# Expert tiles of a mixture-of-experts layer: rows loaded by a transposing DMA, the two weight halves in one wide matmul and a sum on VectorE

### What is the reference?

```python
def _L0_ffn_ref(hidden_states, router_w, ...):       # 160 experts, top 8, inner width 64
    ...
    h1 = jax.nn.silu(jnp.einsum('th,eih->eti', x, w_gate))
    h1w = h1 * combine.T[:, :, None]
    routed = jnp.einsum('eti,ehi->th', h1w, w_down)
    ...
x = x + 0.5 * _L0_ffn_ref(_layernorm(x), ...)        # first expert stage
x = x + _L0_attn_ref(_layernorm(x), ...)
x = x + 0.5 * _L0_ffn_ref(_layernorm(x), ...)        # second expert stage
... # the second layer has no experts
```

### What was edited?

The load of a group becomes a transposing DMA that writes the turned rows straight to SBUF, so that TensorE's eight transposes and ScalarE's copy are gone. The gate's high-by-high and high-by-low products become one matmul of 128 columns; the low-by-high product of 64 columns is added onto the first half in PSUM, and VectorE adds the two halves into a new SBUF buffer, which tanh and gating read. The turned high and low halves of the hidden values get banks of their own; ScalarE copies the high ones, VectorE the low ones. The registers for the gate of group i+1 and the down step of i-3 are loaded ahead of other matmuls instead of just before their own. The loops of ScalarE and VectorE are ordered anew.

```diff
-    xg_load = xg.rearrange("(g t p) d -> g p t d", p=P, t=XG)
+    xg_load = xg.rearrange("(g n) d -> g n d", n=XG * P)
...
-        xe = carve(arena, 0, XLD * XG * 2 * D, F16).rearrange("p (i t d) -> p i t d", i=XLD, t=XG)
-        xeT = carve(arena, 8192, 2 * 2 * XG * P, F16).rearrange("p (i h n) -> p i h n", i=2, h=2)
+        xeT = carve(arena, 0, XLD * 2 * XG * P, F16).rearrange("p (i h n) -> p i h n", i=XLD, h=2)
+        hs = carve(arena, 30720, 2 * XG * INTER).rearrange("p (i t n) -> p i t n", i=2, t=XG)
...
-                            sp.wait_ge(xe_turned, g - XLD + 1)
-                        sp.dma_start(xe[:, i % XLD, :, :], xg_load[i]).then_inc(xe_in[i % XLD], 16)
+                            sp.wait_ge(hid_full, g - XLD + 1)
+                        sp.dma_start_transpose(xeT[:, i % XLD, :, :], xg_load[i]).then_inc(xe_in[i % XLD], 16)
...
-                def rows(i):
+                def gate(i, experts_in):
                     g = l * XGROUPS + i
                     pe.wait_ge(xe_in[i % XLD], 16 * (g // XLD + 1))
                     if g >= 2:
-                        pe.wait_ge(xeT_ready, g - 1)
-                    dst = e_x[g % 2][:, :].bitcast(F16)
-                    for h in range(2):
-                        for t in range(XG):
-                            c = (h * XG + t) * P
-                            mm = nc.tensor.transpose(dst[:, c:c + P], xe[:, i % XLD, t, h * D:(h + 1) * D], c16("ident"))
-                    mm.then_inc(xe_turned, 1)
-
-                def gate(i):
-                    g = l * XGROUPS + i
-                    pe.wait_ge(xeT_ready, g + 1)
-                    if g >= 2:
-                        pe.wait_ge(hu_ready, g - 1)
+                        pe.wait_ge(hs_ready, g - 1)
                     w = wg[:, :, :, :].rearrange("p e h n -> p (e h n)")
-                    for t, e in enumerate(experts_of(i)):
-                        dst = e_g[g % 2][:, t * INTER:(t + 1) * INTER]
-                        xh, xl = [xeT[:, g % 2, h, t * P:(t + 1) * P] for h in range(2)]
-                        nc.tensor.matmul(dst, xh, w[:, bass.ds(e, INTER)], start=(t == 0), stop=False, skip_group_check=True)
-                        nc.tensor.matmul(dst, xl, w[:, bass.ds(e, INTER)], start=False, stop=False, skip_group_check=True)
-                        mm = nc.tensor.matmul(dst, xh, w[:, bass.ds(e + INTER, INTER)], start=False, stop=True,
-                                              skip_group_check=True)
+                    for t, e in enumerate(experts_in):
+                        xh, xl = [xeT[:, i % XLD, h, t * P:(t + 1) * P] for h in range(2)]
+                        nc.tensor.matmul(e_g[g % 2][:, t * P:(t + 1) * P], xh, w[:, bass.ds(e, P)], start=(t == 0), stop=False,
+                                         skip_group_check=True)
+                        mm = nc.tensor.matmul(e_g[g % 2][:, t * P:t * P + INTER], xl, w[:, bass.ds(e, INTER)], start=False,
+                                              stop=True, skip_group_check=True)
                     mm.then_inc(hid_full, 1)
...
                 def turn_h(i):
                     g = l * XGROUPS + i
-                    pe.wait_ge(hh_ready, g + 1)
-                    pe.wait_ge(hl_ready, g + 1)
-                    if g >= 2:
-                        pe.wait_ge(hT_ready, g - 1)
-                    dst = e_h[g % 2][:, :].bitcast(F16)
-                    for h, src in enumerate((hh, hl)):
+                    for dst, src, made, copied, done in ((e_hh, hh, hh_ready, hTh_ready, hh_turned),
+                                                         (e_hl, hl, hl_ready, hTl_ready, hl_turned)):
+                        pe.wait_ge(made, g + 1)
+                        if g >= 2:
+                            pe.wait_ge(copied, g - 1)
                         for t in range(XG):
-                            c = (h * XG + t) * P
-                            mm = nc.tensor.transpose(dst[:, c:c + P], src[:, g % 2, t, :, :].rearrange("p c n -> p (c n)"),
-                                                     c16("ident"))
-                    mm.then_inc(h_turned, 1)
-
-                def down(i):
+                            mm = nc.tensor.transpose(dst[g % 2][:, :].bitcast(F16)[:, t * P:(t + 1) * P],
+                                                     src[:, g % 2, t, :, :].rearrange("p c n -> p (c n)"), c16("ident"))
+                        mm.then_inc(done, 1)
...
+                to_gate = experts_of(0)
                 for i in range(XGROUPS + 3):
                     if i < XGROUPS:
-                        rows(i)
-                    if 0 <= i - 1 < XGROUPS:
-                        gate(i - 1)
+                        gate(i, to_gate)
+                    if i >= 3:
+                        to_down = experts_of(i - 3)
                     if 0 <= i - 2 < XGROUPS:
                         turn_h(i - 2)
-                    if 0 <= i - 3 < XGROUPS:
-                        down(i - 3)
+                    if i + 1 < XGROUPS:
+                        to_gate = experts_of(i + 1)
+                    if i >= 3:
+                        down(i - 3, to_down)
...
-                def copy_rows(i):
-                    g = l * XGROUPS + i
-                    act.wait_ge(xe_turned, g + 1)
-                    if g >= 2:
-                        act.wait_ge(hid_full, g - 1)
-                    nc.scalar.copy(xeT[:, g % 2, :, :].rearrange("p h n -> p (h n)"),
-                                   e_x[g % 2][:, :].bitcast(F16)).then_inc(xeT_ready, 1)
-
                 def tanh(i):
                     g = l * XGROUPS + i
-                    act.wait_ge(hid_full, g + 1)
+                    act.wait_ge(hs_ready, g + 1)
                     if g >= 2:
                         act.wait_ge(hu_ready, g - 1)
-                    nc.scalar.activation(th[:, g % 2, :, :].rearrange("p t n -> p (t n)"), e_g[g % 2][:, 0:XG * INTER],
-                                         ACT.Tanh, scale=0.5).then_inc(th_ready, 1)
+                    nc.scalar.activation(th[:, g % 2, :, :], hs[:, g % 2, :, :], ACT.Tanh, scale=0.5).then_inc(th_ready, 1)
...
+                def copy_high(i):
+                    g = l * XGROUPS + i
+                    act.wait_ge(hh_turned, g + 1)
+                    if g >= 2:
+                        act.wait_ge(y_full, g - 1)
+                    nc.scalar.copy(hT[:, g % 2, 0, :], e_hh[g % 2][:, :].bitcast(F16)[:, 0:XG * P]).then_inc(hTh_ready, 1)
...
                 for i in range(XGROUPS + 4):
                     if i < XGROUPS:
-                        copy_rows(i)
-                    if 0 <= i - 1 < XGROUPS:
-                        tanh(i - 1)
+                        tanh(i)
                     if 0 <= i - 4 < XGROUPS:
                         copy_y(i - 4)
-                    if 0 <= i - 1 < XGROUPS:
-                        high(i - 1)
+                    if i < XGROUPS:
+                        high(i)
+                    if 0 <= i - 2 < XGROUPS:
+                        copy_high(i - 2)
...
+                def add_low_weights(i):
+                    g = l * XGROUPS + i
+                    dve.wait_ge(hid_full, g + 1)
+                    if g >= 2:
+                        dve.wait_ge(th_ready, g - 1)
+                        dve.wait_ge(hu_ready, g - 1)
+                    halves = e_g[g % 2][:, :].rearrange("p (t h n) -> p t h n", t=XG, h=2)
+                    nc.vector.tensor_reduce(hs[:, g % 2, :, :], halves.rearrange("p t h n -> p t n h"), AX.X, ALU.add
+                                            ).then_inc(hs_ready, 1)
+
                 def gated(i):
                     g = l * XGROUPS + i
                     dve.wait_ge(th_ready, g + 1)
+                    dve.wait_ge(hs_ready, g + 1)
                     if g >= 2:
                         dve.wait_ge(hh_ready, g - 1)
-                    nc.vector.scalar_tensor_tensor(
-                        out=hu[:, g % 2, :, :].rearrange("p t n -> p (t n)"),
-                        in0=th[:, g % 2, :, :].rearrange("p t n -> p (t n)"), scalar=1.0,
-                        in1=e_g[g % 2][:, 0:XG * INTER], op0=ALU.add, op1=ALU.mult).then_inc(hu_ready, 1)
+                        dve.wait_ge(hl_ready, g - 1)
+                    nc.vector.scalar_tensor_tensor(out=hu[:, g % 2, :, :], in0=th[:, g % 2, :, :], scalar=1.0,
+                                                   in1=hs[:, g % 2, :, :], op0=ALU.add, op1=ALU.mult).then_inc(hu_ready, 1)
...
-                def copy_h(i):
+                def copy_low(i):
                     g = l * XGROUPS + i
-                    dve.wait_ge(h_turned, g + 1)
+                    dve.wait_ge(hl_turned, g + 1)
                     if g >= 2:
                         dve.wait_ge(y_full, g - 1)
-                    nc.vector.tensor_copy(hT[:, g % 2, :, :].rearrange("p h n -> p (h n)"),
-                                          e_h[g % 2][:, :].bitcast(F16)).then_inc(hT_ready, 1)
-
```

(52 more changed lines are left out.)

### What did one profiled run look like?

How to read it: one execution, slowest core, us unless ns; L and a number is a source line. 1 busy time by engine, 2 the same in 40 slices (tenths; PEclk the granted TensorE clock), 3 DMA queues, 4 the chain that set the end, 5 groups by cost and what they waited for, 6 DMA issues and landing times.

```text
span 2831.6 us, 53481 instructions
## 1 busy us (share of the span) xinstructions
PE 2011.9 (71%) x18866; PEld 1301.9 (46%) x18866; DVE 1597.4 (56%) x4907; ACT 1325.0 (47%) x2217; POOL 1033.6 (37%) x1041
## 2 busy tenths in 40 slices
PE   1221229999289788888971799934488898888897
PEld 1111127777045444445441677732255555555554
DVE  5878736665255867686675456633454454453443
ACT  1121128888145444445530688832155444445443
POOL 4777750000755567662347000045542232210000
PEclk9555559999579989889985899975587777777788
DMA  9442226665211111110011566631110010000000
GB/s 374 180 162 84 67 82 187 188 188 165 54 40 39 40 44 49 47 42 18 26 33 50 161 185 187 187 109 38 42 29 21 23 27 20 23 12 1 5 5 8
DMA packets 271196, 229.71 MB, mean 81 GB/s; under 512 B 24416, under 2 KB 245728, under 8 KB 269280
## 3 DMA queue, kind: packets, MB, share of 16 engines
q1 hardware_dynamic: 238176, 159.12, 18.3%
q0 software_dynamic: 32768, 67.17, 8.3%
HBM read 108.76 MB, written 117.44 MB: 80 GB/s over the span
## 4 chain that ended last, share of the span: by engine, by line
PE 55%; DVE 18%; POOL 12%; issue 11%; ACT 2%; DMA 1%; DVEq 0%; SPq 0%; ACTq 0%; POOLq 0%
POOL xg L501 11%; PE bank L665 5%; PE bank L653 4%; PE two_k L637 4%; PE bank L693 4%; PE two_k L639 3%; PE two_q L625 3%; PE bank L822 3%; PE bank L911 3%; PE bank L899 3%; PE bank L887 3%; PE two_q L751 3%; DVE nmax L1427 3%; PE two_k L783 3%; DVE rarea L1298 2%
## 5 line engine op out<-in xcount | busy, mean ns | idle before, releaser
L518 POOL DMA_INDIRECT yk<-yg,idx_all x512 | 488.7, 955 | 824.5 <-DVE xs_all L1393 366.6
L501 POOL DMA_INDIRECT xg<-rarea,idx_all x512 | 528.6, 1032 | 326.7 <-DVE idx_all L1291 173.3
L1427 DVE TENSOR_REDUCE nmax<-two_q 128x4 f32<-128x1024 f32 (+1 forms) x256 | 262.0, 1023 | 279.5 <-PE two_q L759 276.2
L1102 ACT ACTIVATE arena<-two_k 128x1024 f32<-128x1024 f32 (+1 forms) x256 | 220.9, 863 | 301.7 <-PE two_k L801 300.2
L1015 ACT COPY arena<-two_q 128x1024 f16<-128x1024 f16 x208 | 210.3, 1012 | 134.2 <-PE two_q L625 121.6
L542 PE MATMUL bank<-con,xn 128*128 128x128 f32 x128 | 28.6, 365 | 312.8 <-ACT xn L976 257.5
L1344 DVE SCALAR_TENSOR_TENSOR arena<-arena,two_k 128x256 f32<-128x256 f32 x208 | 87.7, 422 | 287.9 <-ACT arena L1023 287.9
L976 ACT ACTIVATE xn<-xs_all,ln 128x128 f32<-128x128 f32 x128 | 52.5, 482 | 272.0 <-DVE ln L1209 272.0
L625 PE MATMUL two_q<-con,arena 128*128 128x128 f16 x1664 | 129.2, 222 | 69.7 <-DMA arena<-xg 69.7
L637 PE MATMUL two_k<-wg,arena 128*128 x832 | 167.1, 202 | 10.6 <-issue 4.0
L693 PE MATMUL bank<-xT,parx 128*128 128x512 f32 x224 | 158.8, 799 | 21.4 <-DVEq L1483 10.5
(11 more groups left out here) (170 smaller groups left out, 4467.9 us busy)
## 6 DMA issues: line engine op xcount, KB each, us to landing
arena<-xg SPq DMA_DIRECT2D x208, 256.0 KB, 3.0
yg<-arena SPq DMA_DIRECT2D x208, 256.0 KB, 2.5
xg<-yk SPq DMA_DIRECT2D x52, 512.0 KB, 13.5
arena<-wdown SPq DMA_DIRECT2D x8, 1280.0 KB, 6.2
xg<-rarea,idx_all POOLq DMA_INDIRECT x512
yk<-yg,idx_all POOLq DMA_INDIRECT x512
arena<-wgate SPq DMA_DIRECT2D x4, 1280.0 KB, 17.3
xs_all<-x SPq DMA_DIRECT2D x8, 256.0 KB, 9.0
```

Source lines behind the costliest of these rows:

```text
L501: nc.gpsimd.indirect_dma_start(xg, bass.IndirectOffsetOnAxis(idx_all[:, b, c:c + 1], 0), xrow[:, b % 2, t, :], None).then_inc(scattered[b ...
L518: nc.gpsimd.indirect_dma_start(yk[:, n % YBUF, k, :], None, yg, bass.IndirectOffsetOnAxis(idx_all[:, s, c:c + 1], 0)).then_inc(gathered[n ...
L1102: nc.scalar.activation(pbuf[:, i:i + 2, 0:COLS[a]], two_k[:, :, 0:COLS[a]], ACT.Exp).then_inc(exp_done, 1)
L1427: nc.vector.tensor_reduce(nmax[:, k % 2, c:c + 64].rearrange("p (j c) -> p j c", j=2)[:, :, 0:QT], two_q[:, :, :].rearrange("p j (t k) -> ...
```

### What were the times without the change?

| what | value |
|---|---|
| time, median of 3 | 2832.9 us (2832.58 to 2835.34) |
| profiled execution | 2833.7 us, span 2831.6 us |
| TensorE matmuls, busy | 2011.9 us (71%) |
| VectorE, busy | 1597.4 us (56%) |
| ScalarE, busy | 1325.0 us (47%) |
| GpSimd, busy | 1033.6 us (37%) |
| output stores of the expert stages | 208, issued between 418.6 and 1871.6 us |

### What happened to the run time?

Change in run time: +0.57%.

The changed kernel takes 2849.8 us (2848.74 to 2852.52, four runs) against 2834.1 us in the runs beside it: a ratio of 1.0057, 95% interval 1.004 to 1.0075, 15.7 us slower. In the runs of the experiments the executions of each kernel that ran ten times or more, the one of before too, fall on two levels some 38 us apart, and the profiles of before and after are both of the upper one, so kernels are compared by the rows of their expert stages and not by medians alone.

A forecast was written before the change was run, and what follows sets the result against it. TensorE was taken to bound the kernel at 2.84 us a group; afterwards a VectorE-ordered cycle of 2.85 us, with small additions 2.91, gives 208 x 0.07 = 15 us more: 2848 us, range 2824 to 2960.

The forecast's parts named there:

- What bounded the kernel before: Expert stages before the change: TensorE, 97% busy at full clock, 36 matmuls a group, 2.84 us each group.
- The freed TensorE time buys nothing: Expert stages: 24 matmuls a group leave TensorE about 0.9 us to spare, with no gain in time.
- The cycle: Expert group: sum, tanh, gating, high half, low half in succession, next sum behind this low half; 2.85 us.
- the one for tanh: Expert group: tanh from SBUF, or a late copy, may add a few hundredths, making 2.91 us.
- The output copy: Expert group: this copy hides beside gating; a late copy may add a few hundredths of a us.
- The product 208 x 0.07 = 15 us: Two expert stages of 104 groups: 208 periods, each 0.07 us longer, make 15 us more.
- The transposing load as a risk: Expert group's load: no row prices it; if slow on the DMA engines, some 155 us more in all.
- Three times the engine time: Expert group's load: its 256 KB, transposed, might occupy the DMA engines three times as long.
- the forecast's 3.6 us a group: Expert stages: DMA engines' need per group if the transposing load occupied them three times as long.
- The lower clock as a risk: Expert stages: a lower clock on the less busy TensorE would lean the range upward; no size given.
- A faster kernel through shorter tanh and gating: Expert group: each 0.08 us less from SBUF, cycle 2.69 us, about 2802 us; faster by over 0.2%: 0.15.

### Why was the prediction right?

The kernel became 15.7 us slower (2849.8 us, ratio 1.0057), close to the 2848 us forecast. The main cause is the order of VectorE's work in the expert stages: the sum of the two weight halves stands in front of tanh, gating, high half and low half of its own group and behind the low half of the group before, so that the five run one after another on two engines and, group after group, close into a ring. Moving the sum alone, one group earlier and ahead of the low half, took the kernel from 2849.8 to 2759.5 us and a group from 2.886 to 2.48 us, with the same instructions.

- **What bounded the kernel before.** The prediction took 2.84 us a group from a count of matmuls, TensorE being 97% busy. The starts of the low halves give 2.825 and 2.836 us in the two stages, and the chain of work that ended last, read from 560 to 580 us, runs through TensorE alone. Right.
- **The freed TensorE time buys nothing.** TensorE's matmuls in a window of 140 us went from 135 to 96 us and the stage became no shorter; the sum waited 0.0 us for TensorE in 87 groups. Right. The gain that 12 fewer matmuls could bring was hidden behind the ring on VectorE and ScalarE.
- **The cycle.** Forecast from rows of before: 0.69 + 0.38 + 0.42 + 0.62 + 0.69 us, 0.13 for four hand-overs, less 0.08 of overlap, 2.85 us, with 2.91 as the likeliest. Measured means of the links are 0.684 + 0.417 + 0.426 + 0.618 + 0.692 = 2.837 us; with the same 0.13 and 0.08 that is 2.887, and the stage's starts give 2.886. The sum's duration, taken from a line through two other instructions, was 0.69 against 0.684 measured. Of the additions, only the one for tanh was there: 0.417 us reading SBUF, where it had taken 0.38 reading PSUM. The output copy ended with gating and delayed the high half by no more than 0.01 us.
- **One link, one price.** With a copy of half the columns in place of the sum, that instruction took 0.267 us less and the group 0.268 us less. So the chain is not only in the trace: a change of one link moves the period by its own size.
- **The product 208 x 0.07 = 15 us.** Here a size was off and the total came out well by luck. The period rose by 0.050 to 0.061 us, not 0.07, which is 11.5 us over 2 x 103 periods. The stages begin faster, since a row's way to its first low half lost the turn and the copy (7.0 and 6.6 us from the first load's issue, against 8.5 and 8.2 before, 3.1 us in all), and end 0.8 us later. From first load to last store the stages take 9.2 us more. The other 7.4 us of the profiles' 16.6 us lie in stretches that the change does not touch: 1.4 before the first stage, 4.1 between the stages, 1.9 behind the second. In the eight profiles of kernels that differ only inside the expert stages the stretch between the stages took 859.7 to 864.7 us, not in the order of the kernels' times, so one profile can't tell part of that from scatter; what the rest is stays open.
- **The transposing load as a risk.** It was the reason for the range's upper half. With an ordinary load of the same bytes a group took 2.884 us against 2.886: no cost on the path. Three times the engine time was too dark, and so was a DMA share of 1 as the limit, on which the forecast's 3.6 us a group rested: a version of the kernel with the same four experts for every group ran at a share of 1.20. Here the DMA share rose from 0.65 with the ordinary load to 0.79 at the same period and rate.
- **The lower clock as a risk.** It came: 0.88 granted on average from 560 to 700 us against 1.00, in stretches of 2.4 GHz (1.00 from 560 to 576 us) and of 1.2 GHz (0.50 from 616 to 620 us), after TensorE's busy share had gone from 97% to 69%. It cost nothing here, since TensorE's time is not on the ring; loading the registers late again changed nothing either (2.886 us). What lowered it stays open: that version with four fixed experts held 1.00 from 450 to 560 us with TensorE 66% busy.
- **A faster kernel through shorter tanh and gating.** Gating took 0.426 us against 0.422 and tanh 0.417 against 0.38: reading SBUF shortened neither.

One part of the picture could not be had by undoing the sum alone. With three narrow matmuls and no sum, but the rest of the change kept, the kernel took 2866.4 us, 2.99 us a group. There TensorE paced: with fixed experts, so without the register loads and without registers in the matmuls' addresses, that version fell to 2690 us and 2.12 us a group. So the wide matmul is no mere burden: it saves TensorE four matmuls a group, and its sum's place in VectorE's order spends what that brings.

### What carries over to other kernels?

When an engine at 97% is relieved, add up the next ring before counting the gain: take the instructions that must follow one another across engines, from one group to the next, with their measured durations and hand-overs. Work moved to a half-idle engine costs its full duration if it lands between two steps of such a ring, and less, down to nothing, as far as it fits where that engine waits; here the place of one 0.69 us instruction was worth 90 us of 2850. The column of idle time before each instruction tells which: 0.0 before the sum and 0.68 us before the low half showed where it should have stood.

### What did the runs show of the hardware?

A transposing DMA of 256 KB held SyncE's queue for 1.28 us (median) where the ordinary one of the kernel before took 0.36 us, and landed in 3.4 us against 3.0 us; the ordinary one in the changed kernel took 0.51 and 3.1 us. With both loads at the same period and 181 to 182 GB/s the DMA share was 0.79 and 0.65; if load and store share the 0.65 evenly, an estimate, the transposing load occupies the engines (0.79 - 0.325) / 0.325 = 1.4 times as long. It also goes in smaller pieces: from 560 to 700 us, 51213 packets were under 512 bytes, against 1536 with the ordinary load. The Trainium skill, in "Advanced Engine Details and Errata", section "X-Bar Transpose (TRN2)", calls transposing DMAs as fast as regular ones, and then gives about 90% of a copy's bandwidth; these runs differ from both in engine time. "DMA: Bandwidth & Descriptors" of the Trainium skill, section "Latency and other measured facts", tells of a loss of about 30% for a transpose whose middle dimension is not contiguous; whether this load, of 512 whole rows that lie one behind the other, is such a case no run here shows.

The DMA share is no limit that ends at 1: with fixed experts it reached 1.20 at 246 GB/s, and TensorE hardly waited for a load (0.2 us from 450 to 620 us), though ScalarE waited 10.9 us there for stores.

A register load by TensorE took 0.33 us as a rule, and up to 0.98 us. It need not cost that time: the kernel before has two a group of 0.33 us, one at 562.1 us beside its turns of 562.00 to 562.61, and kept TensorE 97% busy. In the version with three narrow matmuls, one of 0.57 us at 603.4 us stood behind the last gate matmul, and TensorE idled 0.65 us before its turns (the profile names a copy of ScalarE as what ended that wait). Matmuls whose weights are addressed by register started 0.08 us apart there, with fixed addresses 0.03 us apart, both at a granted clock of 1.00.
